# Causal mask of a two-head attention step: one product over all 128 rows per head, in place of two over 64 rows

**Profile.** The page is one execution under the profiler, slowest core; times in us unless marked ns, Lnnn a source line. Parts: engine busy times, 40 slices in busy tenths (PEclk is TensorE's granted clock), DMA queues, the critical chain, the costliest instruction groups (busy, mean ns, idle before and its releaser), DMA issues. The chain is left out here.

```text
span 4913.1 us, 94904 instructions
## 1 busy us (share of the span) xinstructions
PE 4287.2 (87%) x31888; PEld 1819.2 (37%) x31888; DVE 4107.9 (84%) x4717; ACT 3556.0 (72%) x4519; POOL 748.0 (15%) x733
## 2 busy tenths in 40 slices
PE   4389999999999999999999998567999999999687
PEld 3223333333333333333333332344555555555454
DVE  6789999999999999999999999635666666666578
ACT  1199999999999999999999999223444444444221
POOL 1400000000000000000000000223444444444100
PEclk7599999999999999999999999688999999999788
DMA  3511111111111111111111111230000000000000
GB/s 112 160 35 32 37 37 37 31 32 37 37 37 32 31 37 37 37 33 30 37 37 37 33 30 25 83 100 4 4 3 3 2 4 4 3 3 3 1 9 22
DMA packets 95746, 160.98 MB, mean 33 GB/s; under 512 B 21025, under 2 KB 64046, under 8 KB 89042
## 3 DMA queue, kind: packets, MB, share of 16 engines
q1 hardware_dynamic: 93538, 154.67, 13.9%
q0 software_dynamic: 2048, 4.21, 0.2%
HBM read 123.07 MB, written 39.95 MB: 33 GB/s over the span
## 5 line engine op out<-in xcount | busy, mean ns | idle before, releaser
L599 ACT ACTIVATE wave<-ps_steps 128x1024 f32<-128x1024 f32 x2560 | 2489.0, 1460 | 20.7 <-PE ps_steps L555 20.7
L640 DVE SCALAR_TENSOR_TENSOR acc<-wave,acur,acc 128x2048 f32<-128x2048 f32 x1024 | 2408.0, 2352 | 53.7 <-ACT wave L599 17.6
L555 PE MATMUL ps_steps<-mrow,kneg 52*128 52x512 bf16 x5120 | 993.6, 385 | 66.4 <-ACT wave L599 50.9
L555 PE MATMUL ps_steps<-mrow,kst 52*128 52x512 bf16 x5120 | 972.3, 376 | 0.0
L555 PE MATMUL ps_steps<-qst,kneg 52*128 52x512 bf16 x5120 | 972.0, 376 | 0.0
L555 PE MATMUL ps_steps<-qst,kst 52*128 52x512 bf16 x5120 | 972.0, 376 | 0.0
L1474 ACT ACTIVATE pr<-ps_s,nb 128x640 f32<-128x640 f32 (+7 forms) x512 | 375.7, 738 | 547.8 <-DVE nb L1518 546.7
L1494 POOL TENSOR_TENSOR pr<-pr,ri 128x640 f32<-128x640 f32 (+7 forms) x512 | 577.7, 1146 | 664.4 <-DVE ri L1523 663.6
L1518 DVE TENSOR_REDUCE nb<-ps_s 128x1 f32<-128x640 f32 (+7 forms) x512 | 364.0, 752 | 373.5 <-PE ps_s L1360 373.5
L555 PEld LDWEIGHTS ps_steps<-mrow,kneg 52*128 52x128 bf16 x5120 | 245.7, 93 | 1058.8 <-ACT wave L599 1025.2
L587 ACT ACTIVATE wt<-acc 128x2048 f32<-128x2048 f32 x257 | 604.5, 2352 | 3.1 <-DVE acc L640 3.1
(11 more groups left out here) (244 smaller groups left out, 3074.7 us busy)
## 6 DMA issues: line engine op xcount, KB each, us to landing
qst<-qs SPq DMA_DIRECT2D x128, 240.0 KB
qst<-qs SPq DMA_DIRECT2D x128, 160.0 KB
qs<-qp SPq DMA_DIRECT2D x120, 128.0 KB, 2.3
qst<-qs SPq DMA_DIRECT2D x128, 80.0 KB
w<-in_w SPq DMA_DIRECT2D x32, 256.0 KB, 3.0
ks<-kp SPq DMA_DIRECT2D x48, 128.0 KB, 2.3
kst<-ks SPq DMA_DIRECT2D x128, 48.0 KB
kneg<-ks SPq DMA_DIRECT2D x128, 48.0 KB
```

Of the source, the lines that this page charges most:

```text
L555: last = nc.tensor.matmul(ps[:, slot[m], a, :], k, q, start=start, stop=stop, skip_group_check=True)
L599: nc.scalar.activation(wave[:, f, qh, :, :], ps[:, slot[m], :, :], ACT.Sin, scale=TURN).then_inc(sines, 1)
L640: nc.vector.scalar_tensor_tensor(out=total, in0=wave[:, f], scalar=acur[:, w, f:f + 1], in1=total, op0=ALU.mult, op1=ALU.add).then_inc(sum ...
```

**Old kernel.**

| what | before |
|---|---|
| time, median of 3 runs | 4915.84 us (4912.64 to 4916.11) |
| profiled execution: its own time / its span | 4914.89 us / 4913.1 us |
| mean granted TensorE clock, share of full | 0.945 |
| busy over the whole span: PE, VectorE, ScalarE, GpSimd | 87%, 84%, 72%, 15% |
| from 3425 to 4525 us, attention of the second layer: idle time of PE by its waits | 22.1 us by issue, 9.7 us by VectorE's copy of the transposes (L1540), 8.0 us by ScalarE's exponentials (L1474) |
| L1360, the mask products | 1024 matmuls and 1024 weight loads, 3361.6 to 4572.0 us |

**Reference program.**

```python
q = jnp.einsum('bsd,hed->bhse', x, wq)
k = jnp.einsum('bsd,hed->bhse', x, wk)
v = jnp.einsum('bsd,hed->bhse', x, wv)
scores = jnp.einsum('bhse,bhte->bhst', q, k) / scale
causal_mask = jnp.triu(jnp.ones((s, s), dtype=bool), k=1)
scores = jnp.where(causal_mask, jnp.asarray(NEG, scores.dtype), scores)
weights = jax.nn.softmax(scores, axis=-1)
heads = jnp.einsum('bhst,bhte->bhse', weights, v)
```

**Change tried.** The tiles `idm` and `msk` held the identity and the mask in two halves of 64 rows, both halves once in partitions 0 to 63 and once in partitions 64 to 127. Now they hold both matrices whole, over 128 partitions. The mask of each head is one product over 128 rows, where it was a sum of two products over 64 rows, one per half. Two constant loads take the place of eight.

```diff
-        idm, msk = sb("idm", [P, 2, P], BF16), sb("msk", [P, 2, P], BF16)
+        idm, msk = sb("idm", [P, P], BF16), sb("msk", [P, P], BF16)
...
-            for lo in LO:
-                for half in range(2):
-                    sp.dma_start(idm[lo:lo + HD1, half, :], g.src["k_identb"][HD1 * half:HD1 * (half + 1)]).then_inc(const_in, 16)
-                    sp.dma_start(msk[lo:lo + HD1, half, :], g.src["k_mask"][HD1 * half:HD1 * (half + 1)]).then_inc(const_in, 16)
+            sp.dma_start(idm[:], g.src["k_identb"]).then_inc(const_in, 16)
+            sp.dma_start(msk[:], g.src["k_mask"]).then_inc(const_in, 16)
...
-            pe.wait_ge(const_in, 128)
+            pe.wait_ge(const_in, 32)
...
-                for half in range(2):
-                    for hh, lo in enumerate(LO):
-                        last = nc.tensor.matmul(ps_s[:, hh, col, d:d + P], idm[lo:lo + HD1, half, :], msk[lo:lo + HD1, half, :],
-                                                start=False, stop=half == 1, skip_group_check=True)
+                for hh in range(2):
+                    last = nc.tensor.matmul(ps_s[:, hh, col, d:d + P], idm[:], msk[:], start=False, stop=True, skip_group_check=True)
                 last.then_inc(score_mm, 1)
```

**Predicted.** TensorE was taken to bound the second attention; a gain of 0 to 0.05 us a step, up to 13 us, less a few us for later maxima, gave 4909 us, with 4890 to 4920 us holding it 8 times in 10.

**After the run.** Run time stayed within half a per cent, up by 0.2%.

| kernel | median | range | runs | mean granted clock, mean over the runs |
|---|---|---|---|---|
| before | 4915.79 us | 4906.15 to 4924.33 | 19 | 0.9443 (over 29 later runs of before) |
| after | 4926.47 us | 4919.26 to 4930.08 | 19 | 0.9424 |

The ratio is 1.002, with a 95% interval of 1.0013 to 1.0027: the change makes the kernel slower by about 10 us (6 to 13 us).

What follows compares the result with a forecast made beforehand.

Steps and rivals of the forecast that it cites:

- TensorE sets the pace in this stage: Second attention: TensorE, busy 98.46 of 100 us against VectorE's 66.67, bounds it, so its time saved is the change's worth.
- half products run side by side: Mask products: the two heads' halves share the array on separate rows, so four halves stream in about 0.11 us.
- the naive 26 us: Scores to first transpose: two whole products at 0.11 us replace 0.21 us, 256 x 0.10 = 26 us gained; not believed.
- the passage between 64-row and 128-row work moves ahead of the mask: Around the mask: the 0.10 us passage isn't removed; a bf16 load is exposed instead of fp32, gaining 0 to 0.05 us a step.
- PE waits for those chains in few places, so I take off a few us: After the mask: maxima and exponentials begin some 0.1 us later, which costs only a few us of the gain.
- My own case for the other side: Each step: costlier passage behind fp32 scores, or later maxima lengthening PE's waits, by 0.05 us: 4929 us; slower by over 0.2%, chance 0.13.
- The eight constant loads: Kernel start: these loads aren't on the path, as PE starts behind VectorE's memsets; no gain counted.

**Why the prediction was wrong.**

The forecast was 4909 us, between 4890 and 4920; it is 4926.47 us, against 4915.79 us before, and slower instead of faster. A step here is the work on one block of 128 queries for two heads; 32 steps (four sequences of blocks 0 to 7) make a pass, and 8 passes the attention.

**The main cause.** A whole mask product makes TensorE's work shorter by 0.037 us a step, but the masked scores are ready 0.10 us later. In three of eight blocks of queries (5, 6 and 7) the step's period is set by the chain from the scores over the maxima and exponentials, or by VectorE's copies queued behind the maxima, and there the 0.10 us is paid in full. 3 x 0.10 - 5 x 0.037 = +0.12 us per eight steps, 3.7 us in all: 9.7 us lost against 5.9 gained. With whole products in the other five blocks alone the kernel was faster, ratio 0.999 (0.9981 to 0.9998), and with them in these three alone slower, 1.0025 (1.0016 to 1.0034). The rest of the loss went along with a lower granted clock, 0.9424 for 0.9443 on average. Over all runs of five kernels (before, the change, the two partial changes, and one that is told next) the time rises by 2.8 us for each 0.001 that the mean clock is lower, so this is worth some 5 us; that is a slope over runs, not a test. It doesn't need the whole products: a kernel with the half products of before and four steps lengthened by 0.11 us each, so that its pass is as long as with the change, took 1.0021 of the time of before (1.0012 to 1.0030), at a clock of 0.9426. What lowers the clock isn't shown.

**That TensorE sets the pace in this stage** was right for five blocks in eight. From a busy share of 98.46% I took it for all. The waits of before already said otherwise: 29 waits of 0.28 us for the exponentials and 29 of 0.34 us for the copies, in 232 steps. They are small in sum, but each stands once in eight steps, so the periods of blocks 5 and 7 were set by the chain and not by TensorE's work. Block 6 didn't show there: PE's idle time ahead of the scores behind it was 0.02 us.

**That half products run side by side**, so that the naive 26 us wouldn't come, was right. Making each of them twice took 0.11 us a step and not 0.21, and 28 us in the whole, in one run.

**That the passage between 64-row and 128-row work moves ahead of the mask**, with 0 to 0.05 us a step to gain, was right: +0.10 us in front of the mask, -0.09 behind it, -0.05 in the transposes, 0.037 less in the sum. The number of passages in a step didn't change. The Trainium skill, in TensorEngine Tiling (Array Packing), section Tiling Modes, states that "Changing tiling mode (not just tile) drains the TensorE", and that different tiles can load weights and multiply in parallel. On the second the trace agrees, with 0.055 us for each further pair of half products; on the first it shows that a passage costs about 0.10 us, and not what the 0.10 us consists of.

**The step that failed** is this: "PE waits for those chains in few places, so I take off a few us". The 0.1 us by which the mask ends later was right, but it was priced as a small correction. It wasn't multiplied by the steps that wait: 32 x 3 x 0.10 = 9.7 us, against a gain of 32 x 5 x 0.037 = 5.9 us in the rest. My own case for the other side, "the later maxima lengthen PE's waits", was the one that came true, in three steps of eight rather than in all. That its 4929 us lie near the measured time is luck: it took a net loss of 0.05 us in every step, 13 us in all, where the step periods give 3.7 us and the rest came with the clock. The granted clock stood in no term of the sum, and a 0.0019 lower mean clock goes with some 5 us, more than the net of the step periods.

**The eight constant loads** were left out as off the path. Nothing in the runs speaks against it: the first scores began at 3361.2 and 3356.8 us in two profiles of before, and at 3361.7 and 3364.3 in two of the change, but two executions of before alone differ by 4.4 us, so the trace cannot price two loads against eight.

What stays open: at an equal clock, by the same slope, the change lies 5.6 and 4.8 us above before (its two sets of runs), whole products in blocks 0 to 4 alone 5.2 us below and in blocks 5 to 7 alone 10.9 above, each to within about 2 us. The step periods give 3.7 above, about 6 below and about 10 above. So they account for the two parts, and for most of the whole. Open is also what lowers the clock. In the profiles part of the difference lay ahead of the second attention, where the programs are the same: up to 3340 us the granted clock was 0.946 and 0.944 in two profiles of before, and 0.943 in both of the change.

**What to carry to other kernels.**

Where TensorE looks 98% busy, list the periods of the steps one by one: those that end on a wait, even one of 0.3 us, belong to a chain, and a change that makes TensorE's work shorter but its result later loses there. Here products over 64 rows that run in pairs cost no more than whole ones (0.055 us a pair), and in the steps that end on such a wait it paid to leave the mask in the 64-row form of the scores ahead of it, whose result is awaited. Here the best of the tried forms was whole products only where the period is TensorE's own. And before a difference of 0.2% is put down to a mechanism, compare the mean granted clock of the runs: 0.002 of it went with as much as half the effect.

**What the runs showed of the hardware.**

- A switch between products over 64 rows and products over 128 rows costs about 0.10 us of TensorE's time, on whichever side of the mask it stands: 0.21 us for four half products (0.11 of them streaming), or 0.42 instead of 0.32 us for the scores ahead of a whole product. The first weight load behind the switch starts with its own product (0.00 us ahead in the median of every block), where without a switch the mask's load starts 0.11 to 0.43 us ahead of its product.
- After the idle stretch of 2.9 to 3.6 us at the end of a pass, the granted clock fell to its lower level in 54 of 56 passes over eight profiles (six of seven in the first profile of before and in the first of the change, seven of seven in the others), and the first step then took 1.4 to 2.9 us more. It isn't always the same: the sums over seven passes lie between 12.4 and 17.7 us.
- Two kernels with different mask products but passes of nearly the same length had nearly the same lower mean clock, 0.9426 and 0.9424, where before had 0.9443. Whether the length is the reason isn't shown: passes 1.2 us longer and 0.8 us shorter went with 0.9438 and 0.9440.
